# Sampling only the rows a deformable tap can reach, in a two-layer deformable convolution

## The diff under test

For a tap of row displacement d (-1, 0, 1) and offsets within 2.999, block t's four rows are read only from positions in the rows 4t - d - 3 to 4t - d + 6, ten at most. `rows_of(t, tap)` gives them. G and its making stay whole; the matmuls that use it skip the other columns.

- In layer two `pieces(u, tap)` cuts each tap's columns to those rows: mostly 280 columns in place of 336; the number of matmuls stays.
- In layer one the positions of a block are ordered by row, then tap, then column (`by_row`), in place of tap, then row, then column. A half of 504 columns is then two rows of nine taps. `reached(t, r, h)` gives for each half the spans of taps that block t reaches: one span of 504, or two of 168 and 84. Each span is a matmul of its own (times three passes).
- So that the order fits, stage 1 stores the positions in pieces of 28 numbers, and the sampler loads `cm` and `row` in four pieces per partition; the weight products read `xo` in runs of 28 positions in place of 112.

```diff
+def rows_of(t, tap):
+    d = tap // 3 - 1
+    return max(0, RB * t - d - 3), min(S, RB * (t + 1) - d + 3)
...
+    if by_row:
+        to = to.rearrange("r (i k j) -> k (r i) j", i=RB, j=S)
+        view = lambda t: t[:].rearrange("k h (i j) -> k (h i) j", j=S)
...
+        if self.by_row:
+            each = src.rearrange("(i x) -> i x", i=RB)
+            sp.dma_start(self.cm[:, n % 2].rearrange("p k j -> p (k j)").rearrange("p (i x) -> p i x", i=RB),
+                         each[:, JW // RB:].partition_broadcast(BP)).then_inc(self.s_cmin[n % 2], 16)
+            sp.dma_start(self.row[:, slot, :].rearrange("p (i x) -> p i x", i=RB),
+                         each[:, 0:JW // RB].partition_broadcast(BP)).then_inc(self.s_rowin[slot], 16)
+            return
...
+        def reached(t, r, h):
+            if smp.plan is plans[ANY]:
+                return [(0, 2 * ROW)]
+            spans = []
+            for i in range(2):
+                taps = [n for n in range(TAPS)
+                        if rows_of(t, n)[0] <= RB * r + 2 * h + i < rows_of(t, n)[1]]
+                if taps:
+                    spans.append((i * ROW + taps[0] * S, i * ROW + (taps[-1] + 1) * S))
+            if len(spans) == 2 and spans[0][1] == spans[1][0]:
+                spans = [(spans[0][0], spans[1][1])]
+            return spans
...
-                            mm = three_passes(pe, ps_x[:, q, 0:JW // 2],
...
+                            for i, (lo, hi) in enumerate(reached(t, r, h)):
+                                at = h * 2 * ROW
+                                mm = three_passes(pe, ps_x[:, q, lo:hi],
...
-                                    lambda a: xo[:, ct, a, at:at + w, tap * BP:(tap + 1) * BP],
+                                    lambda a: xo[:, ct, a, at:at + w, :].rearrange(
+                                        "p r (i k j) -> p (r i) k j", k=TAPS, j=S)[:, :, tap, :],
...
-        def pieces(u):
+        def pieces(u, tap):
...
+            t, rs = now["units"][u]
+            reach = rows_of(t, tap) if smp.plan is plans[NEAR] else (0, S)
             for i, grp in enumerate(GROUPS):
...
+                lo = max(reach[0], RB * max(rs[0], grp[0]))
+                hi = min(reach[1], RB * (min(rs[-1], grp[-1]) + 1))
+                if lo < hi:
+                    a, at, w = (lo - RB * rs[0]) * S, (lo - RB * grp[0]) * S, (hi - lo) * S
```

More of the change, by code:

```diff
@@ L259, in sum_quarters_pe, with store_positions_sp @@
                   ).then_inc(k.s_sum, 1)
-def store_positions_sp(sp, b, to, pos, msk, k):
+def rows_of(t, tap):
+    d = tap // 3 - 1
+    return max(0, RB * t - d - 3), min(S, RB * (t + 1) - d + 3)
+def store_positions_sp(sp, b, to, pos, msk, k, by_row=False):
     sp.wait_ge(k.s_pos, since(2 * (b + 1)))
     sp.wait_ge(k.s_msk, since(2 * (b + 1)))
-    to = to.rearrange("r (k q) -> k r q", q=BP)
-    view = lambda t: t[:].rearrange("k h q -> k (h q)").rearrange("k (r q) -> k r q", q=BP)
+    if by_row:
+        to = to.rearrange("r (i k j) -> k (r i) j", i=RB, j=S)
+        view = lambda t: t[:].rearrange("k h (i j) -> k (h i) j", j=S)
+    else:
+        to = to.rearrange("r (k q) -> k r q", q=BP)
+        view = lambda t: t[:].rearrange("k h q -> k (h q)").rearrange("k (r q) -> k r q", q=BP)
     sp.dma_start(to[0:2 * TAPS], view(pos)[0:2 * TAPS]).then_inc(k.s_posout, 16)
@@ L482, in _ @@
                 sp.dma_start(xT_d[b], xt[:].rearrange("p t h c -> p (t h c)")).then_inc(k.s_xtout, 16)
-                store_positions_sp(sp, b, pos_d[b], pos, msk, k)
+                store_positions_sp(sp, b, pos_d[b], pos, msk, k, by_row=True)
             sp.wait_ge(k.s_xtout, since(16 * B))
@@ L609, with __init__ @@
 class Sampler:
-    def __init__(self, nc, c, stage, kept, plan, pos_slots, g_at, g_free):
+    def __init__(self, nc, c, stage, kept, plan, pos_slots, g_at, g_free, by_row=False):
         def sb(name, shape, dt=F32):
             return c.enter_context(nc.sbuf_tensor(f"{stage}_{name}", shape, dt))
-        self.kept, self.plan, self.slots = kept, plan, pos_slots
+        self.kept, self.plan, self.slots, self.by_row = kept, plan, pos_slots, by_row
         self.row = sb("row", [BP, pos_slots, JW])
@@ L644, in load, with column_or_mask, as_loaded @@
                      ).then_inc(self.s_rowin[slot], 16)
+    def column_or_mask(self, slot, i):
+        if not self.by_row:
+            return self.cm[:, slot, i, :]
+        both = self.cm[:, slot].rearrange("p k j -> p (k j)")
+        return both.rearrange("p (i c x) -> p i c x", i=RB, c=2)[:, :, i, :]
+    def as_loaded(self, t):
+        return t.rearrange("p (i x) -> p i x", i=RB) if self.by_row else t
     def landed(self, eng, sems, b, m):
@@ L662, in act @@
                 act.wait_ge(k.s_col, since(L * b + m))
-                act.activation(self.dcol[:], self.cm[:, m % 2, 0, :], ACT.Abs,
+                act.activation(self.as_loaded(self.dcol[:]), self.column_or_mask(m % 2, 0), ACT.Abs,
                                bias=negq[:, NB:NB + 1]).then_inc(k.s_dcol, 1)
@@ L694, in dve @@
                 dve.wait_ge(k.s_hcol, since(L * b + m + 1))
-                dve.tensor_tensor(self.col[:, m % self.slots, :], self.dcol[:],
-                                  self.cm[:, m % 2, 1, :], ALU.mult).then_inc(k.s_col, 1)
+                dve.tensor_tensor(self.as_loaded(self.col[:, m % self.slots, :]),
+                                  self.as_loaded(self.dcol[:]), self.column_or_mask(m % 2, 1), ALU.mult
+                                  ).then_inc(k.s_col, 1)
             dve.wait_ge(k.s_drow, since(P * b + n + 1))
@@ L765, in stage_layer1 @@
                  for band in (NEAR, ANY)}
-        smp = Sampler(nc, c, "l", kept, None, 2, g_at, None)
+        smp = Sampler(nc, c, "l", kept, None, 2, g_at, None, by_row=True)
+        ROW = TAPS * S
+        def reached(t, r, h):
[10 more added lines that the diff above has]
+            return spans
         def before_in_slot(n):
@@ L994, in sample @@
                                 pe.wait_ge(k.s_xolo, since(4 * NB * b + max(0, 4 * (r - 1) + q + 1)))
-                            mm = three_passes(pe, ps_x[:, q, 0:JW // 2],
-                                              lambda a: xt[:, t, a, ct * 128:(ct + 1) * 128],
-                                              lambda a: g[:, n % GS, a, half(h)],
-                                              n == pairs[0], n == pairs[-1])
+                            for i, (lo, hi) in enumerate(reached(t, r, h)):
+                                at = h * 2 * ROW
+                                mm = three_passes(pe, ps_x[:, q, lo:hi],
+                                                  lambda a: xt[:, t, a, ct * 128:(ct + 1) * 128],
+                                                  lambda a: g[:, n % GS, a, at + lo:at + hi],
+                                                  n == pairs[0] and not i, n == pairs[-1])
                             if n == pairs[-1] and q < 3:
@@ L1248, in start @@
             now["units"] = UN[band]
-        def pieces(u):
-            rs = now["units"][u][1]
+        def pieces(u, tap):
+            t, rs = now["units"][u]
+            reach = rows_of(t, tap) if smp.plan is plans[NEAR] else (0, S)
             for i, grp in enumerate(GROUPS):
[L1254 to L1257, removed]
+                lo = max(reach[0], RB * max(rs[0], grp[0]))
+                hi = min(reach[1], RB * (min(rs[-1], grp[-1]) + 1))
+                if lo < hi:
+                    a, at, w = (lo - RB * rs[0]) * S, (lo - RB * grp[0]) * S, (hi - lo) * S
                     yield i, slice(a, a + w), slice(at, at + w)
@@ L1434, in sample @@
                         for mt in range(CT):
-                            for i, cols, at in pieces(u):
+                            for i, cols, at in pieces(u, n0 + d):
                                 first = (mt, i) not in begun
```

## The program it belongs to

```python
def deform_conv(x, w_p, b_p, w_m, b_m, w_c):
    offset = conv2d(x, w_p, b_p)                 # 9 row offsets and 9 column offsets per pixel
    m = sigmoid(conv2d(x, w_m, b_m))             # 9 masks per pixel
    p = offset + p0 + pn                         # p0: the pixel, pn: the tap's place in 3x3
    # bilinear reading of x at p, per tap
    x_off = g_lt * gather(lt) + g_rb * gather(rb) + g_lb * gather(lb) + g_rt * gather(rt)
    x_off = x_off * m
    return einsum('bchwn,ocn->bohw', x_off, w_c.reshape(O, C, 9))
h = relu(deform_conv(gn(x), ...)); x = x + deform_conv(h, ...)
```

## Baseline

| | us |
|---|---|
| runs (three) | 5371.45, 5387.49, 5381.23; median 5381.23 |
| profiled execution, its own time | 5388.78 |
| its span, first to last instruction | 5387.0 |
| stage 1 (0 to 192) and the start of layer one (to 239) | 239 |
| layer one from its first weight product (239 to 1828) | 1589 |
| stage 3 (1828 to 2142, with the first products of layer two) | 314 |
| layer two (2142 to 3872) | 1730 |
| attention (3872 to 5387) | 1515 |

### One profiled run, no edit

How to read it: one execution, slowest core, us unless ns; L and a number is a source line. 1 busy time by engine, 2 the same in 40 slices (tenths; PEclk the granted TensorE clock), 3 DMA queues, 4 the chain that set the end, 5 groups by cost and what they waited for, 6 DMA issues and landing times. The chain is left out here.

```text
span 5387.0 us, 107828 instructions
## 1 busy us (share of the span) xinstructions
PE 4753.9 (88%) x42040; PEld 3435.8 (64%) x42040; DVE 2615.3 (49%) x3971; ACT 2288.3 (42%) x4033; POOL 621.7 (12%) x756
## 2 busy tenths in 40 slices
PE   4599999999999676999999999999778888888887
PEld 2387887887888544666666666666545555555554
DVE  5634434434434356443544434434356565565565
ACT  4534334334334255332333333333255565555554
POOL 0000000000000000000000000000024353444344
PEclk9799999999999888999999999999889888888898
DMA  4222222222221243121221311312123313331331
GB/s 160 81 65 65 75 66 64 75 69 61 75 65 55 74 171 112 41 90 45 80 74 43 95 54 57 90 45 80 35 71 83 84 35 86 81 77 44 82 75 44
DMA packets 121840, 393.76 MB, mean 73 GB/s; under 512 B 32494, under 2 KB 51422, under 8 KB 117140
## 3 DMA queue, kind: packets, MB, share of 16 engines
q1 hardware_dynamic: 121332, 386.43, 24.4%
HBM read 300.32 MB, written 66.18 MB: 68 GB/s over the span
## 5 line engine op out<-in xcount | busy, mean ns | idle before, releaser
L140 PE MATMUL m_ps_y<-weights,m_hh 128*112 128x512 f16 (+1 forms) x6720 | 1363.8, 360 | 36.0 <-issue 22.0
L140 PE MATMUL l_ps_h<-l_xo,weights 128*128 128x224 f16 (+1 forms) x13824 | 1196.5, 248 | 11.3 <-issue 10.7
L140 PEld LDWEIGHTS l_ps_h<-l_xo,weights 128*128 128x128 f16 x13824 | 1172.3, 98 | 50.6 <-issue 14.8
L140 PEld LDWEIGHTS m_ps_y<-weights,m_hh 128*112 128x112 f16 x6720 | 844.9, 131 | 478.0 <-issue 50.4
L1767 DVE SCALAR_TENSOR_TENSOR a_sm<-a_ring,a_sm 112x392 f16<-112x392 f32 (+9 forms) x1408 | 650.0, 496 | 424.9 <-ACT a_sm L1866 413.6
L1866 ACT ACTIVATE a_sm<-a_ring 112x392 f16<-112x392 f32 (+9 forms) x1408 | 578.6, 450 | 466.7 <-PE a_ring L1952 269.0
L1972 PE MATMUL a_acc<-a_sm,a_v 112*64 112x392 f16 (+7 forms) x6720 | 585.1, 298 | 108.9 <-DVE a_sm L1767 103.4
L1660 POOL TENSOR_TENSOR a_sm<-a_sm,a_mask 112x392 f16<-112x392 f16 (+4 forms) x640 | 505.8, 797 | 741.4 <-DVE a_sm L1767 662.4
L1374 DVE TENSOR_TENSOR m_y<-m_ps_y,m_y 112x512 f16<-112x512 f32 x280 | 178.3, 637 | 795.3 <-ACT m_y L1330 795.3
L1330 ACT ACTIVATE m_y<-m_ps_y 112x512 f16<-112x512 f32 x280 | 154.5, 552 | 908.8 <-PE m_ps_y L140 908.8
L1940 PE MATMUL a_ring<-a_stacks 128*112 128x336 f16 (+11 forms) x1984 | 438.0, 311 | 81.2 <-DVE a_sm L1767 30.3
(11 more groups left out here) (178 smaller groups left out, 3959.2 us busy)
## 6 DMA issues: line engine op xcount, KB each, us to landing
l_cm<-pos_d SPq DMA_DIRECT2D x56, 882.0 KB, 6.0
m_cm<-pos_d SPq DMA_DIRECT2D x56, 882.0 KB, 6.5
a_stacks<-q_d SPq DMA_DIRECT2D x144, 196.0 KB, 7.6
h_d<-l_h SPq DMA_DIRECT2D x56, 448.0 KB, 3.0
o_h<-h_d SPq DMA_DIRECT2D x56, 448.0 KB, 3.7
m_h<-h_d SPq DMA_DIRECT2D x56, 448.0 KB, 3.4
l_row<-pos_d SPq DMA_DIRECT2D x56, 441.0 KB, 7.1
m_row<-pos_d SPq DMA_DIRECT2D x56, 441.0 KB, 7.3
```

Of the source, the lines that this page charges most:

```text
L140: mm = pe.matmul(out, lhs(a), rhs(b), start=start and i == 0, stop=stop and i == 2, skip_group_check=True)
```

## Expected

TensorE's matmul columns were taken to bound both deformable layers: 55.9 + 55.8 - 1.8 - 2 = 107.9 us gained, 5280.9 us from the profiled execution, 5273 us against the median. Range 5255 to 5316 us, forecast chance 0.82.

## Timing with the edit

New time over old: 0.9837, so faster.

The changed kernel takes 5291.48 us, the median of four executions (5286.44 to 5295.44), against 5377.86 us (5371.45 to 5387.49, four) for the kernel before beside it: a ratio of 0.9837, with an interval from 0.9819 to 0.9856, or 86.4 us less. Forecast were 107.9 us less and a time of 5273 us; the time lies inside the range. 21 us of the gain did not come: layer one alone gained 31 us less than forecast, and smaller differences in the other stages make up for a part of that.

A forecast was written before the change was run, and what follows sets the result against it.

The forecast's parts named there:

- Layer two's term: Layer two's samples: narrower matmuls, count unchanged, save 6.97 us per image, 55.8 us in all, bounds 50.6 and 60.6.
- The short ones: Sample matmuls of few columns: 84 columns taken at 43 ns, 56 at 37 ns, 168 at 72.4 ns.
- the line: TensorE's matmul price, fitted to distances between starts in the trace: 2.3 ns plus 0.417 ns per column.
- The 43 and 37 ns: Prices taken for sample matmuls of 84 and 56 columns, for which the fitted column price gave 37.3 and 25.7 ns.
- The 2 us for the first load: Layer one's first pair waits for `cm` in smaller pieces, once: 2 us more, bounds 0 and 6.
- Rival B: Weight load of 98 ns is a floor for each matmul; 5391 us, no change; chance 0.03.
- the rule of 81 ns: Skill's 81 ns per weight load and matmul, as floor under short matmuls: gains 29 and 18 us, about 5338 us.
- C: Rival: loads in smaller pieces outrun their cover, so TensorE waits for ScalarE's `l_h`; 5299 us; chance 0.06.
- D: Rival: another engine meets the freed time, G late in layer one or `ys` in layer two; 5327 us; chance 0.03.
- rival A: Each added run in layer one's weight products costs 2.3 ns, 167 us lost; 5440 us; chance 0.06.
- Layer one's term: Layer one's samples: 576 matmuls of 504 columns become 168 and 84; gain 55.9 us, bounds 52.5 and 59.2.
- the loss of the first image: First image's five pairs are sampled while TensorE waits for G, so 1.8 us of layer one's gain is lost.

The follow-up runs named there:

- the order alone written out: Changed kernel with every sample at whole width and both layers' image loops written out on TensorE: 5335.37 us, 0.9904 of the kernel before.
- the whole written out: Changed kernel with both layers' image loops written out on TensorE: 5210.77 us, 0.9680 of the kernel before.
- the kernel before moved by as many: Kernel before with 18 unneeded 28-column matmuls, 36 instructions, added ahead of layer one's loop: 5398.15 us, ratio 1.0037.
- the one moved by four matmuls: Changed kernel with four unneeded 28-column matmuls, eight instructions, added ahead of layer one's loop: 5273.71 us, 0.9810 of the kernel before.

## Review

### Why the prediction was right and where it failed

**What held.** That TensorE's columns set both layers. The whole came inside the range, but by luck in part: 30 us of its room upward stood there for the runs and 6 for the loads, and what filled it was a cost that no term and no rival had. Layer two's term: 55.8 us forecast, 55.0 with the loops and 60.9 without them, against an upper bound of 60.6. The short ones lie on the line: 38.3 and 37.8 ns at 84 columns, 26.7 at 56, 119.4 at 280. With these prices layer two gives 162 x 119.4 + 72 x (95.8 + 84.0 + 72.4) + 36 x (49.0 + 37.8 + 26.7) = 41.59 us an image, a gain of 59.7; layer one 122.4 - 576 x (72.4 + 38.3) = 58.6, less the 1.8 of the first image 56.8, and the order alone written out less the whole written out shows 1545.6 - 1489.7 = 55.9. The 43 and 37 ns taken between the line and the nearest row were too cautious. The 2 us for the first load were not paid: the first weight product starts at 238.2 us, before at 239.1. Rival B is out by the same rows: nothing stands at 98 ns, and the rule of 81 ns that the prediction set against itself is not borne out either. C is out: `l_h` still keeps TensorE waiting 0.6 us. D is out for the kernel as changed: the only named wait of layer two is 1.0 us for `m_y`.

**What was off in size.** The order was set at 0, with 30 us as its bound; it costs 8.0. The row taken, two runs against one, was too coarse for 0.7 ns in 96. It is what rival A described, at a twentieth of that rival's price; that runs of 56 bytes cost nothing, as was worked out beside that rival, doesn't hold here.

**The step that failed.** Layer one's term: 54.1 us forecast after the loss of the first image, 23.0 measured. The prediction read the earlier trace rows as "seven places where a loop begins anew" and let the 28.4 us stand on both sides of the sum. They were not a constant: the turns cost 24.9 us more after the change. The same 36 instructions that sample the first image, costed at 1.8 us as work, also moved the loop; of the 24.9 us this is about 20, as the kernel before moved by as many shows, and it is the second stall. Most of the remaining 5 is the longer stall at the branch, whose cause stays open. The order took another 8.0, and the price of the short ones gave 2.7 back (576 x 4.7 ns): 54.1 - 24.9 - 8.0 + 2.7 = 23.9 against 23.0 measured. The profile before held the sign of it: the second "issue" row, of `l_ps_h`, six times, for stalls 17 matmuls into the loop, which no branch explains and no engine ends.

### What to carry to other kernels

When the rows of an engine that sets the end show "issue" waits at loop turns, look at how many instructions run between the branch and the next stall, and treat the place as something that any edit ahead of the loop can move: here 36 instructions cost layer one 20 us, and 8 more gave it 39 back, of which layer two's loop, moved by the same 8, lost 16. To learn what a change is worth, measure both versions with the loop written out, or try the loop at a few places, before you believe a small difference. And where a loop turns seldom, writing it out can be worth as much as the change: 58 us on the kernel before (5380.85 - 5322.32) and about 80 on the kernel after (5291.48 - 5210.77), with six and seven turns.

### What the runs showed of the hardware beyond that

A turn costs more than its standing: of the 48.5 us of layer one's turns before, 20.1 are matmuls at the lower clock level after the stall (12 matmuls of 504 columns took 4.41 us there, against 2.71 in the earlier trace rows). A loop's branch need not be slow at all: in the offset stage it took 3.3 to 4.0 us before, and 0.2 us, with no second stall, in the kernel after and in the one moved by four matmuls, though that loop was not edited; that its instructions happened to stay on the chip would fit this, and is not shown. In layer two's loop of the kernel after, the second stall came after 18 instructions in three of seven turns and was absent in four. The three are those in which the eight matmuls ahead of it began at the full clock, 216 ns apart; in the other four they were at the 1.2 GHz level, 427 ns apart, and eight of them lasted 3.3 us or more, longer than the 2.7 to 3.2 after which the three stalls end. So slow matmuls ahead of a stall cost less than they seem to. And a matmul of 56 columns with a weight load of its own was followed by the next after 26.7 ns.
